# A vision tower on one core: key-major attention work moved one step behind the query-major scores

## The diff under test

- The mask leaves TensorE: each head's row maximum becomes one `tensor_tensor_reduce` on VectorE (add the mask, take the maximum), 24 an image, in place of nine `reduce_max`.
- The key-major scores, exponentials, cuts and weighted sums of image n - 1 run in step n, all nine units, each right behind the query-major unit of the same number; weighted sum 2, the transposes back, normalisation and projection of image n - 2 run in step n too.
- `QS`, `KS` and `VA` have three buffers.
- Biases are a 97th row of `WA` and `WP`, against a row of ones in `XNT` and `ONT`. The copy with bias becomes a plain copy of 512 columns, the residue one operation instead of two; the bias and copy operations at the end are gone.
- Normalising before attention and copying the values go from VectorE to ScalarE; first setting of constant rows goes from GpSimd to VectorE.
- The hardware loops become straight code; `LGT` has four buffers; banks are reassigned.

```diff
-                    nc.tensor.matmul(bank[:, :], IDB[:, :], MASKQ[:, :, :]..., start=False, stop=True).then_inc(s_ps, 1)
...
-                    nc.tensor.matmul(bank[:, :]...[:, :, P:S], IDB[:, :], MASKQ[:, 0:2, :],
-                                     start=False, stop=True).then_inc(s_ps, 1)
...
-                if r == 0:
-                    nc.vector.reduce_max(MX[:, 0, HG * g:HG * (g + 1)], bank[:, :].rearrange("p (h k) -> p h k", h=4), AX.X)...
-                else:
-                    nc.vector.reduce_max(MX[:, 1, HG * g + 2 * r - 2:HG * g + 2 * r], bank[:, :]..., AX.X)...
+                t, keys, heads = (0, P, HG) if r == 0 else (1, S, 2)
+                for j in range(heads):
+                    h = HG * g + (j if r == 0 else 2 * (r - 1) + j)
+                    ins = nc.vector.tensor_tensor_reduce(JUNK[:, r, j * keys:(j + 1) * keys], bank[:, j * keys:(j + 1) * keys], MASKQ[:, S - keys:S], 1.0, LOWEST,
+                                                         ALU.add, ALU.max, MX[:, t, h:h + 1])
+                ins.then_inc(max_ok, 1)
...
-                for m in range(2):
-                    ins = nc.vector.scalar_tensor_tensor(RES[:, 2 * w + m, :], BANK[MB][0:HALF, m * S:(m + 1) * S],
-                                                         BQK[:, 2 * w + m:2 * w + m + 1], PART[0][:, 2 * w + m, :], ALU.add, ALU.subtract)
+                nc.vector.tensor_tensor(RES[:, 2 * w:2 * w + 2, :], bank[0:HALF, :].rearrange("p (m s) -> p m s", m=2),
+                                        PART[0][:, 2 * w:2 * w + 2, :], ALU.subtract).then_inc(r_ok, 1)
...
         (VectorE, new order)
+            def step(n):
+                row_max(n, 0)
+                row_max(n, 1)
+                if front:
+                    rest(n + 1, 0)
+                row_max(n, 2)
+                minus_max(n, 0)
+                row_max(n, 3)
+                if front:
+                    rest(n + 1, 1)
+                row_max(n, 4)
+                if old:
+                    normalise(n - 2, 0)
+                    normalise(n - 2, 1)
+                row_max(n, 5)
+                minus_max(n, 1)
+                row_max(n, 6)
+                row_max(n, 7)
+                if old:
+                    residual(n - 2)
+                row_max(n, 8)
+                minus_max(n, 2)
+                if old:
+                    residual_statistics(n - 2)
...
         (TensorE, new order)
+                def both(u):
+                    scores(n, u)
+                    if back:
+                        scores_t(n - 1, u)
...
+                both(0)
+                if back:
+                    max_t(n - 1, 2)
+                if front:
+                    qk(n + 1, 0)
+                both(1)
+                if old:
+                    weighted(n - 2, 2)
+                both(2)
+                if front:
+                    qk(n + 1, 1)
+                both(3)
+                if back:
+                    weighted(n - 1, 0)
+                max_t(n, 0)
+                both(4)
+                if old:
+                    out_t(n - 2, 0)
+                    out_t(n - 2, 1)
+                both(5)
+                if front:
+                    v_proj(n + 1)
+                both(6)
+                if old:
+                    on_t(n - 2)
+                if back:
+                    weighted(n - 1, 1)
+                both(7)
+                max_t(n, 1)
+                if old:
+                    project(n - 2)
+                both(8)
+                if ahead:
+                    xn_t(n + 2)
```

More of the change, by code:

```diff
@@ L14 @@
 HALF = D // 2
+HB = HALF + 1
 F0, F1, F2 = CH, 4 * CH, 16 * CH
@@ L31, with after @@
 SCALE = 0.25
+LOWEST = -3.0e38
+DEEP = 3
 TERMS = (((0, 1, 2), (3, 4), (5,)), ((0, 3, 5), (1, 4), (2,)))
[L35 to L51, removed]
+def after(engine, semaphore, count):
+    if count > 0:
+        engine.wait_ge(semaphore, count)
 def vit_tower_kernel(nc, x0, x1, x2, ix0, ix1, ix2, w0, w1t, w2t, wft, bcol, bf,
-                     wa, bqk, bv, wp, bp, wint, wext, sel, identf, identb, maskq, interp,
+                     wa, wab, wp, wpb, wint, wext, sel, identf, identb, maskq, interp,
                      out):
@@ L148, in vit_tower_kernel @@
         X2T = [sb(f"X2T{i}", [HALF, 2, QD * P]) for i in range(2)]
-        LGT = sb("LGT", [P, P])
+        LGT = [sb(f"LGT{i}", [P, P]) for i in range(4)]
         LG = sb("LG", [P, NT, NP])
@@ L240, in _ @@
                 sp.dma_start(RH[GP * F0:GP * F0 + T2, b, :], Z2[r:r + T2, b // 8, :]).then_inc(ld_z2, 16)
[L242 to L279, removed]
+            def stack(i, w, n):
+                sp.wait_ge((p0_ok, p1_ok, p2_ok)[n], 2 * i + w + 1)
+                dst = (QS, KS)[w][i % DEEP]
+                for k in TERMS[w][n]:
+                    sp.dma_start(dst[HS * k:HS * (k + 1), :, :].rearrange("r h s -> r (h s)"),
+                                 PART[n][:, 2 * w:2 * w + 2, :].rearrange("p m s -> p (m s)")).then_inc(stacked[w], 16)
@@ new lines, in maxima @@
+            def maxima(i, g):
+                sp.wait_ge(mt_ok, G * i + g + 1)
+                sp.dma_start(QS[i % DEEP][KQ:KM, HG * g:HG * (g + 1), :], MT[:, g, :]).then_inc(m_in[g], 16)
+            def step(n):
+                front = n + 1 < B
+                own = 0 <= n < B
+                if front:
+                    after(sp, st_ps, SU * (n - 1))
+                    stack(n + 1, 0, 0)
+                if 1 <= n <= B:
+                    maxima(n - 1, 2)
+                if front:
+                    stack(n + 1, 0, 1)
+                    stack(n + 1, 0, 2)
+                    stack(n + 1, 1, 0)
+                if own:
+                    maxima(n, 0)
+                if front:
+                    stack(n + 1, 1, 1)
+                    stack(n + 1, 1, 2)
+                if own:
+                    maxima(n, 1)
@@ L281, in _ @@
+            for n in range(-1, B + 1):
+                step(n)
             for k in range(NQ):
@@ L297, in _, with low, causal @@
                     pool.indirect_dma_start(G0[:, t, g, :], None, x0, bass.IndirectOffsetOnAxis(ap=I0[:, j:j + 1], axis=0)).then_inc(g0_in[t], 16)
[L298 to L305, removed]
             pool.memset(CARRY[:, :], 0.0).then_inc(va_init, 1)
-            pool.wait_ge(va_init, 7)
-            def low(b, w):
-                pool.wait_ge(p1_ok, b.count(2, w + 1))
+            pool.wait_ge(va_init, 1)
+            def low(i, w):
+                pool.wait_ge(p1_ok, 2 * i + w + 1)
                 pool.tensor_tensor(PART[2][:, 2 * w:2 * w + 2, :], RES[:, 2 * w:2 * w + 2, :], PART[1][:, 2 * w:2 * w + 2, :],
                                    ALU.subtract).then_inc(p2_ok, 1)
[L315 to L321, removed]
+            def causal(i, g, own):
+                after(pool, carried, 6 * i + 2 * g + own)
+                pool.wait_ge(exp_ok, SU * i + 3 * g + 2 + own)
                 pool.tensor_tensor(CARRY[:, 1:2], CARRY[:, 0:1], CARRY[:, 0:1], ALU.add).then_inc(carried, 1)
@@ L328, in causal, with step @@
                                        pattern=[[0, n], [1, P]], channel_multiplier=-1).then_inc(cut_ok, 1)
[L330 to L353, removed]
+            def step(n):
+                front = n + 1 < B
+                back = 1 <= n <= B
+                if back:
+                    causal(n - 1, 0, 0)
+                    causal(n - 1, 0, 1)
+                if front:
+                    low(n + 1, 0)
+                    low(n + 1, 1)
+                if back:
+                    causal(n - 1, 1, 0)
+                    causal(n - 1, 1, 1)
+                    causal(n - 1, 2, 0)
+                    causal(n - 1, 2, 1)
+            for n in range(-1, B + 1):
+                step(n)
             for k in range(2, NQ):
@@ L446, in exp @@
-            def exp(b, par, v):
-                act.wait_ge(st_ps, b.count(SU, v + 1))
-                if not b.first and v % 3 == 0:
-                    act.wait_ge(av_ps, (b - 1).count(3, v // 3 + 1))
-                nc.scalar.activation(PT[:, v, :], BANK[T_BANK[(SU * par + v) % 2]][:, :], ACT.Exp, scale=SCALE).then_inc(exp_ok, 1)
-            def maxima(b, g):
-                act.wait_ge(mt_ps, b.count(G, g + 1))
-                bank = MA if g == 0 else MB
-                nc.scalar.copy(MT[:, g, :], BANK[bank][0:2 * HG, 0:S // 2].bitcast(bf16)).then_inc(mt_ok, 1)
@@ new lines, in middle, with values, outputs_t @@
+            def middle(i, w):
+                act.wait_ge(r_ok, 2 * i + w + 1)
+                nc.scalar.copy(PART[1][:, 2 * w:2 * w + 2, :], RES[:, 2 * w:2 * w + 2, :]).then_inc(p1_ok, 1)
+            def values(i):
+                act.wait_ge(v_ps, i + 1)
+                after(act, av_ps, G * (i - 2))
+                nc.scalar.copy(VA[i % DEEP][:, :, :, 0:HS], BANK[MB][:, 0:TT * D].rearrange("p (t h d) -> p t h d", t=TT, h=H)).then_inc(v_ok, 1)
+            def outputs_t(i):
+                act.wait_ge(t2_ps, i + 1)
```

(229 more changed lines are left out.)

479 lines of the change are left out of this document (171 added, 308 removed).

## The computation

```python
h = tok(x)                                            # (16, 256, 192)
n = layernorm(h)
q, k, v = split(n @ W_attn + b_attn)                  # 12 heads x 16
scores = where(causal, q @ k.T / 4, -inf)             # 256 x 256 per head
h = h + softmax(scores) @ v @ W_proj + b_proj
h = h + fff(layernorm(h))                             # 21 nodes, path of 10 decisions, gelu
```

## Baseline

| engine or operation | value |
|---|---|
| profiled execution, span | 442.91 us, 441.2 us |
| TensorE busy, whole span | 346.0 us, 78% |
| VectorE busy | 288.3 us, 65% |
| ScalarE busy | 218.2 us, 49% |
| GpSimd busy | 171.8 us, 39% |
| one exponential, ScalarE L450, 128x512 | 595 ns, nine an image |
| value addition, VectorE L695 | 353 ns, two an image |
| projection bias, VectorE L728 | 555 ns, one an image |
| copies, VectorE L734 and L738 | 360 and 246 ns, one each an image |
| step of an image in the middle | 17.7 us |

### One profiled run, no edit

The page is one execution under the profiler, slowest core; times in us unless marked ns, Lnnn a source line. Parts: engine busy times, 40 slices in busy tenths (PEclk is TensorE's granted clock), DMA queues, the critical chain, the costliest instruction groups (busy, mean ns, idle before and its releaser), DMA issues.

```text
span 441.2 us, 9207 instructions
## 1 busy us (share of the span) xinstructions
PE 346.0 (78%) x2968; PEld 250.5 (57%) x2968; DVE 288.3 (65%) x747; ACT 218.2 (49%) x435; POOL 171.8 (39%) x339
## 2 busy tenths in 40 slices
PE   0840028787878999999999999989999999869755
PEld 0530004765455676766667667767677667547534
DVE  0000014546758688888888878888788868788686
ACT  0300022653266555656556555556664656475653
POOL 5777770002144425344433344543434444336110
PEclk9965559869799999999999999999999999999866
DMA  5961100003123132131220311312213123000008
GB/s 133 193 114 20 19 8 15 1 1 105 50 65 97 31 91 63 47 107 37 72 88 21 108 53 55 100 36 81 72 36 108 45 65 100 12 3 1 1 1 285
DMA packets 33677, 28.03 MB, mean 64 GB/s; under 512 B 7098, under 2 KB 33208, under 8 KB 33656
## 3 DMA queue, kind: packets, MB, share of 16 engines
q1 hardware_dynamic: 32088, 25.41, 20.7%
q0 software_dynamic: 1568, 2.36, 2.5%
HBM read 5.34 MB, written 3.15 MB: 19 GB/s over the span
## 4 chain that ended last, share of the span: by engine, by line
PE 51%; DVE 16%; issue 8%; ACT 7%; DMA 6%; another core or an unknown queue 5%; SPq 4%; POOL 2%; DVEq 0%; ACTq 0%
PE bank L1020 7%; PE bank L1031 5%; SPq L251 4%; PE bank L1109 4%; DMA QS<-MT 4%; PE bank L1052 3%; DVE MX L678 3%; PE bank L1141 3%; PE bank L1094 3%; PE bank L1090 2%; PE bank L1009 2%; PE bank L998 2%; PE bank L1073 2%; PE bank L1125 2%
## 5 line engine op out<-in xcount | busy, mean ns | idle before, releaser
L450 ACT ACTIVATE PT<-bank 128x512 f32<-128x512 f32 x144 | 82.4, 595 | 14.9 <-PE bank L1090 10.3
L312 POOL TENSOR_TENSOR PART<-RES,PART 96x512 bf16<-96x512 f32 x32 | 36.9, 1153 | 96.4 <-ACT PART L430 95.7
L678 DVE TENSOR_REDUCE MX<-bank 128x2 f32<-128x512 f32 x96 | 64.3, 683 | 8.2 <-PE bank L1053 6.1
L327 POOL TENSOR_SCALAR_AFFINE_SELECT PT<-PT 128x256 f32<-128x256 f32 x144 | 66.5, 475 | 0.0
L323 POOL TENSOR_TENSOR CARRY<-CARRY 1x1 f32<-1x1 f32 x96 | 18.1, 188 | 122.9 <-ACT PT L450 122.7
L1020 PE MATMUL bank<-XNT,WA 96*96 96x256 f32 x256 | 63.2, 391 | 1.9 <-DVE RES L686 1.0
L676 DVE TENSOR_REDUCE MX<-bank 128x4 f32<-128x512 f32 x48 | 33.0, 688 | 30.6 <-PE bank L1048 30.6
L1020 PEld LDWEIGHTS bank<-XNT,WA 96*96 96x96 f32 x256 | 40.1, 167 | 13.8 <-issue 3.1
L423 ACT ACTIVATE PART<-bank,BQK 96x256 bf16<-96x256 f32 x64 | 26.5, 462 | 24.0 <-PE bank L1020 24.0
L1052 PE MATMUL bank<-KS,QS 96*128 96x256 bf16 x192 | 37.3, 275 | 0.7 <-DVE MX L676 0.7
L297 POOL DMA_INDIRECT G<-x,I x32 | 30.6, 956 | 9.8 <-issue 9.8
(11 more groups left out here) (133 smaller groups left out, 670.7 us busy)
## 6 DMA issues: line engine op xcount, KB each, us to landing
QS<-PART SPq DMA_DIRECT2D x96, 96.0 KB, 2.9
KS<-PART SPq DMA_DIRECT2D x96, 96.0 KB, 3.0
out<-HT SPq DMA_DIRECT2D x8, 384.0 KB, 2.5
LH<-interp SPq DMA_DIRECT2D x1, 1280.0 KB
QS<-MT SPq DMA_DIRECT2D x48, 4.0 KB
G<-x,I POOLq DMA_INDIRECT x42
WA<-wa SPq DMA_DIRECT2D x1, 432.0 KB
RH<-Z SPq DMA_DIRECT2D x16, 12.0 KB, 1.8
```

Source lines behind the costliest of these rows:

```text
L312: pool.tensor_tensor(PART[2][:, 2 * w:2 * w + 2, :], RES[:, 2 * w:2 * w + 2, :], PART[1][:, 2 * w:2 * w + 2, :], ALU.subtract).then_inc(p2 ...
L327: pool.affine_select(out=e, in_=e, compare_op=ALU.is_ge, fill=0.0, base=0, pattern=[[0, n], [1, P]], channel_multiplier=-1).then_inc(cut_o ...
L450: nc.scalar.activation(PT[:, v, :], BANK[T_BANK[(SU * par + v) % 2]][:, :], ACT.Exp, scale=SCALE).then_inc(exp_ok, 1)
L678: nc.vector.reduce_max(MX[:, 1, HG * g + 2 * r - 2:HG * g + 2 * r], bank[:, :].rearrange("p (h k) -> p h k", h=2), AX.X).then_inc(max_ok, 1)
```

## Forecast, written ahead of the run

The prediction took TensorE to bound the middle, 16.9 us an image against VectorE's 14.5. It summed 444 us before, minus 15 for the middle, plus 4 for the tail, to 433 us, between 412 and 458.

## Measured

Change in run time: +6.4%.

The kernel became slower: 470.02 us median (468.88 to 474.68) against 443.69 us in the runs beside it; the ratio is 1.0636 with a 95% interval of 1.0591 to 1.0682. Times are medians of all executions of a run, while ratios and their intervals leave out the slower executions that some runs have at a lower granted clock, so a time divided by another need not give the ratio beside it.

The account below looks back on a forecast made before the run.

Parts of the forecast that it names:

- The mask leaves TensorE: Middle: nine mask matmuls fewer take 1.3 us an image off TensorE; 16.7 us an image, 15 us saved over 15 images.
- The price of the masked maxima: VectorE, each image: 24 maxima cost 8.6 us, delivering their results up to 3.9 us, half taken; 15.4 us of work.
- the feared way to slower: Each maximum's result costs 162 ns or more; VectorE needs 17.4 us an image, kernel about 463 us; chance 0.28.
- the prediction's 13.5 us without the results: VectorE's work an image: 3.5 us that stay, 8.6 for the maxima, 1.4 for two wide residues; result delivery not counted.
- The tail: End of the kernel: later exponentials lengthen it by six exponentials of 0.595 us, about 4 us.

## Review

### Why the prediction was wrong

The forecast was 433 us, 11 less than before; the kernel took 470 us, 26 more. The main cause is that the change made the two ends of the kernel 35 us longer while the sixteen steps between them gained only 5.3 us: the startup, up to the first query-major scores, went from 114.4 to 128.4 us, and the tail, from the end of the last row maximum to the end of the kernel, from 50.1 to 71.4 us.

- **The mask leaves TensorE: right in kind, smaller in yield.** The prediction took 1.3 us an image off TensorE, expected steps of 16.7 us and put the gain at 15 us. Over whole steps of the middle TensorE's work fell from 16.9 to 15.5 us an image, as forecast, but its idle time rose from 0.9 to 1.6 us, and a step went from 17.8 to 17.09 us. TensorE now idles in two places in every image, before the transposes of the maxima (for VectorE) and before the transposes back (for ScalarE). In TensorE's groups of after, 160 to 360 us:

```profile
L1086 PE MATMUL bank<-ID,OT 128*128 128x128 f32 x66 | 11.1, 277 | 7.2 <-ACT MT L435 7.2
L1037 PE MATMUL bank<-IDB,MP 128*8 128x128 bf16 x71 | 9.9, 221 | 10.4 <-DVE MP L696 10.4
```

  That is 17.6 us over 11.7 steps, 1.5 us each. Nor did every step gain: eleven in the middle gained 8.2 us together and the three in front of them 0.5 us, but from the first scores of the last image but one to the last maximum 3.3 us were lost. That leaves 5.3 of the 15 us. Why the last two steps lost was not tried.

- **The price of the masked maxima: overstated, in the harmless direction.** The prediction gave 24 maxima 8.6 us and their results half of a 162 ns operation each, 10.5 us in all. A maximum lasts 285 or 419 ns and the operation that delivers the result 83 ns, but each maximum starts before the one in front has ended. From the order of time of after, pairs of maxima of 128 and of 256 columns:

```profile
395.97 0.29 DVE L668 CUSTOM_DVE_ANT_0 JUNK<-bank,MASKQ 128x128 bf16<-128x128 f32 x1
396.18 0.08 DVE L668 DVE_READ_ACCUMULATOR2_ANT MX<- 128x1 f32 x1
396.18 0.29 DVE L668 CUSTOM_DVE_ANT_0 JUNK<-bank,MASKQ 128x128 bf16<-128x128 f32 x1
...
399.04 0.42 DVE L668 CUSTOM_DVE_ANT_0 JUNK<-bank,MASKQ 128x256 bf16<-128x256 f32 x1
...
399.38 0.42 DVE L668 CUSTOM_DVE_ANT_0 JUNK<-bank,MASKQ 128x256 bf16<-128x256 f32 x1
```

  The next one starts 0.21 or 0.34 us later, so twelve of each take 6.6 us at this pitch and 7.3 us of busy time in a step (73.30 us in ten steps), against nine reductions of 0.684 us (6.2 us) before. VectorE has 13.2 us of work an image (158.34 us in twelve steps), not 15.4, and the feared way to slower, results of 162 ns or more that make VectorE the bound, did not happen. That 13.2 lies near the prediction's 13.5 us without the results is luck: the maxima came out 1.3 us cheaper than its 8.6, the rest of VectorE's work 1.0 us dearer than its 4.9. The Trainium skill, page "VectorE: DVE Perf Modes", section "Two Vector instructions with no wait between them", says that an operation with an accumulator output is two instructions; the trace agrees (a second one of 83 ns for each).

- **The tail: the failed term.** The prediction priced the work that the delay moves behind the last maximum (key-major units 0 to 5 of the last image) by its exponentials' own time, six of 0.595 us, "about 4 us". The tail grew by 21.3 us. With these six units not computed the kernel took 469.08 us, 1 us less than with them, so their own time was not the price. With the finishing of the last image but one (its transposes back, normalisation, projection and residual) left out as well, it took 465.51 us, and the tail fell from 71.4 to 65.3 us. With what was then left put in the order of the kernel before, it took 453.12 us, and the tail was 53.1 us, against 50.1 before the change. In this sequence about 6 us are the work that the delay leaves there, 12 us are the order in which the in-order programs hold the rest (tokens of the tree ahead of the last units, and tokens that wait for GpSimd ahead of the last weighted sum), and 3 us are not assigned. The split belongs to this sequence: with all the work left in, VectorE writing the tokens that TensorE waited for took 6.2 us off the tail, the units put ahead of the tokens 6.0, and both together no more than either. The forecast asked how long the moved work is, not behind what it stands.

- **The startup: a term that was missing.** The prediction did not count the settings of constant rows that go from GpSimd to VectorE. Eleven of them fill 12.5 us in front of VectorE's first copy of image patches, on the path to every token. Moved to the start of VectorE's program, where it waits for gathers, they let the kernel take 454.53 us instead of 470.02, with the first scores at 112.3 us.

- **The clock had a part in both.** In the startup it was low already ahead of the settings. The 32 matmuls in front of them (67.11 to 77.61 us) came behind 11.90 us without work for TensorE, ran at a granted clock of 0.50, the lower level of 1.2 GHz, and took 10.50 us. The same 32 took 5.41 us at 1.00 in the kernel before, and again in the run with the settings moved. They had begun 3.1 us earlier than before the change, so they ended only 2.0 us later; the settings' 12.5 us come on top. For the tail, busy time after in two stretches:

```profile
402.00:410.00 8.00, 6.05 (x51) 4.12 (x52) 2.92 (x10) 5.47 (x11) 1.76 (x5) 0.57 0.00 1
420.00:430.00 10.00, 7.94 (x60) 6.17 (x64) 0.64 (x3) 2.77 (x6) 4.87 (x11) 0.50 0.00 0
```

  The granted clock, the third number from the end, was 0.57 and 0.50, at or near the lower level. TensorE had waited 2.56 us for the first token transposes of the tail and 3.55 us for those that GpSimd feeds. Eight token transposes took 1.94 us at 403.95 us and 1.04 us at full clock, at 410.36 us. In the kernel before, the tail from 391 to 410 us ran at 1.00, and with VectorE writing the tokens so did the stretch from 420 to 430 us. How much of the tail's 12 us of order comes through the clock was not separated.

### What to carry to other kernels

A pipeline with one more step of delay has to be priced at its two ends, not by the moved work's own duration: list, for each in-order engine, what stands ahead of the last image's work when no new image comes to overlap with it. A job that is free on one engine is not free on another: setting constant rows filled 12.5 us ahead of the one copy that everything waited for, and at the start of the same program it delayed nothing (first scores at 112.3 us, against 114.4 before the change). A gain of 5.3 us over sixteen steps does not carry 35 us at the ends, so the stretches of the span are compared first.

### What the hardware showed

- Maxima with the mask added in the same operation run back to back on VectorE at 0.21 us (128 columns) and 0.34 us (256 columns), less than their own 0.285 and 0.419 us; the 83 ns result operation adds nothing that shows between them.
- Setting two rows of 3072 bf16 elements took 2.62 us, one row of 512 float elements 0.48 us and 128 rows of 360 float elements 0.36 us: the count of elements in a row decides, not the number of rows. The Trainium skill, page "VectorE: DVE Perf Modes", section "Zero memsets can be issued as uint32 (trn2)", says that a setting takes one cycle per element whatever the type; the trace agrees that the type makes no difference that shows: from the end of the setting in front to its own end, 3072 bf16 elements took 3.31 us and 512 float elements 0.54 us, 1.08 and 1.05 ns an element. The rows' own lengths give less, 0.84 ns an element ((2.62 - 0.48) us over 2560 elements); no run here shows how long a cycle is.
